# Row maxima by 32-query blocks of four heads in column tiles

## What was changed

In stacks 2 and 3 a max unit takes four heads and one block of 32 queries: four matmuls of 96 rows by 32 columns, one in each column tile, write the four quarters of one PSUM bank. Its keys are a chunk of 512, or in the diagonal chunk those up to the end of the block's tile (128, 256, 384 or 512). A stack still has 24 units, now with 9,216 columns in all where they were 12,288. Units stand only on odd steps, those of the value products, in all rounds. The maxima now lie by block and head over the partitions, so a table spreads them over columns and a product with a folding matrix takes the place of the transpose; the DMA source has 64 rows of 32 elements instead of 16 of 128 in each of its two transfers. The last stack's units take 12 steps instead of 11.

```diff
+SLOTTED = (2, 3)
+BLOCK_UNITS = [(gg, a, c) for gg in range(2) for a in range(TT) for c in range(a // 4 + 1)]
-LAST_UNITS = TT + 3
+LAST_UNITS = TT + 4
+ROWSETS = [(t, None) for t in range(NT)]
+SLOT_TABLES_STEP = 3
+def block_unit(v):
+    gg, a, c = BLOCK_UNITS[v]
+    w = OWN * SHARES * (a % 4 + 1) if c == a // 4 else CH
+    return gg, a, c, w, gg * TT + a
...
             steps = steps[:LAST_UNITS]
-            after_step[steps[-1] + 3].append(("max rows", t + 1))
+            after_step[steps[-1] + 2].append(("max rows", t + 1))
         whole, done, at = sum(width(p) + P for p in steps), 0, 0
         for p in steps:
             done += width(p) + P
+            if p % 2 == 0:
+                continue
             upto = len(items) * done // whole
...
+            pool.tensor_scalar(block_strip[:, :], kpos_row[:, :], qpos_col[:, 1:2], NEG, ALU.is_gt, ALU.mult).then_inc(s_bstrip, 1)
...
# unit_max (VectorE)
+                if t in SLOTTED:
+                    _, a, c, w, col = block_unit(v)
...
+                    dst, scores = mx[:, t, c, col:col + 1], ring_bank(x)[:, 0:w]
+                    if c == a // 4:
+                        dve.tensor_tensor_reduce(junk[:, AT[x] % RING, 0:w], scores, block_strip[:, CH - w:CH], 1.0, LOW, ALU.add,
+                                                 ALU.max, dst).then_inc(s_emptied, 1)
+                    else:
+                        dve.tensor_reduce(dst, scores, AX.X, ALU.max).then_inc(s_emptied, 1)
+                    return
...
+            def slot_tables():
+                dve.tensor_reduce(slots[:, :], ident[:, :].rearrange("p (b n) -> p b n", b=HG), AX.X, ALU.max).then_inc(s_slots, 1)
+                dve.tensor_reduce(fold[:, :], ident_b[:, :].rearrange("p (b n) -> p n b", b=HG), AX.X, ALU.max).then_inc(s_slots, 1)
+            def slotted_parts(r):
...
+                dve.tensor_tensor(out=mf[:, c0:c1], in0=mx[:, t, 0, c0:c1], in1=mx[:, t, 1, c0:c1], op=ALU.max).then_inc(s_mf, 1)
...
+                dve.tensor_tensor(out=mfx[:, e0:e1].rearrange("p (g b a) -> p g b a", b=HG, a=TT),
+                                  in0=mf[:, c0:c1].rearrange("p (g a) -> p g a", a=TT).unsqueeze(2).to_broadcast(shape),
+                                  in1=slots[:, :].unsqueeze(1).unsqueeze(3).to_broadcast(shape), op=ALU.mult).then_inc(s_mfx, 1)
...
+                dve.tensor_copy(mbx[:, at:at + n], mfx[:, e0:e1]).then_inc(s_m1, 1)
...
+                dve.tensor_tensor(out=mbx[:, at + n:at + 2 * n], in0=mfx[:, e0:e1], in1=mbx[:, at:at + n],
+                                  op=ALU.subtract).then_inc(s_mb, 1)
...
# fill (TensorE)
+                    if t in SLOTTED:
+                        gg, a, c, w, _ = block_unit(v)
+                        for b in range(HG):
+                            j = gg * HG + b
+                            m = pe.matmul(bank[b * SLOT:(b + 1) * SLOT, 0:w], qs[0:TERMS, t, j, a * OWN:(a + 1) * OWN],
+                                          ks(t)[0:TERMS, j, c * CH:c * CH + w], start=True, stop=True)
+                        m.then_inc(s_filled, 1)
+                        return
...
+                        pe.matmul(bank[0:c1 - c0, 0:OWN], mbx[:, c0:c1], fold[:, :], start=True, stop=True).then_inc(s_filled, 1)
+                    else:
+                        pe.transpose(bank[0:MROWS * HT * QT, :].bitcast(BF16)[:, 0:P], mb[:, :], ident_b[:, :]).then_inc(s_filled, 1)
```

More of the change, by code:

```diff
@@ L201, in ring_schedule @@
             at = upto
+        assert at == len(items)
     for o in range(NO):
@@ L245, in moved_upto, with block_kernel @@
     return 16 * NTERMS * (n // SB + 1)
-def block_kernel(nc, x, xq, wq, bq, wk, bk, wv, bv, wo, bo, down, rb, lb, kpos, qpos, out):
+def block_kernel(nc, x, xq, wq, bq, wk, bk, wv, bv, wo, bo, down, rb, lb, kpos, qpos, qpos_cols, out):
     with ExitStack() as ctx:
@@ L258, in block_kernel @@
         strip = sb("strip", [P, CH])
+        block_strip = sb("block_strip", [P, CH], BF16)
         k_rows = sb("k_rows", [TT + MROWS, L], BF16)
         q_rows = sb("q_rows", [TT, NQ], BF16)
-        qpos_col = sb("qpos_col", [P, 1])
+        qpos_col = sb("qpos_col", [P, 2])
         qpos_blocks = sb("qpos_blocks", [TT, OWN])
@@ L285, in block_kernel @@
         mt = sb("mt", [MROWS * HT * QT, P], BF16)
+        slots, fold = sb("slots", [P, HG]), sb("fold", [P, OWN], BF16)
+        mfx, mbx = sb("mfx", [P, HT * TT]), sb("mbx", [P, MROWS * HT * TT], BF16)
+        ms = sb("ms", [MROWS * HT * TT, OWN], BF16)
         junk = sb("junk", [P, RING, CH], BF16)
@@ L334, in block_kernel @@
         s_pool, s_vec, s_masks = sem("pool_consts"), sem("vector_consts"), sem("masks_ready")
+        s_bstrip, s_slots, s_mfx = sem("block_strip_ready"), sem("slot_tables_ready"), sem("row_max_in_slots")
         s_stat, s_aggr, s_var, s_rstd, s_ln = sem("ln_stats"), sem("ln_aggregated"), sem("ln_var_ready"), sem("ln_rstd_ready"), sem("ln_scale_and_shift_ready")
@@ L356, in block_kernel, with load_max_rows @@
         block = ctx.enter_context(nc.Block())
-        def load_max_rows(queue, t):
-            queue.wait_ge(s_emptied, EMPTIED["max rows", t])
-            n = HT * QT
+        def load_max_rows(queue, r):
+            t, h = ROWSETS[r]
+            queue.wait_ge(s_emptied, EMPTIED["max rows", r])
             for m in range(MROWS):
-                queue.dma_start(qs[MAX_ROW + m:MAX_ROW + m + 1, t, :, :].rearrange("p j l -> p (j l)"),
-                                mt[m * n:(m + 1) * n, :]).then_inc(s_mrow, 16)
+                row, n = qs[MAX_ROW + m:MAX_ROW + m + 1, t, :, :], HT * QT
+                if t in SLOTTED:
+                    n, half = HT * TT, HG * TT
+                    if h is None:
+                        source = ms[m * n:(m + 1) * n, :]
+                    else:
+                        row, source = row[:, h * HG:(h + 1) * HG, :], ms[m * half:(m + 1) * half, :]
+                else:
+                    source = mt[m * n:(m + 1) * n, :]
+                queue.dma_start(row.rearrange("p j l -> p (j l)"), source).then_inc(s_mrow, 16)
         @block.sync
@@ L394, in _ @@
             sp.dma_start(kpos_all[:, :], kpos.rearrange("(a n) -> a n", a=1).to_broadcast([TT, L])).then_inc(s_pos, 16)
-            sp.dma_start(qpos_col[:, :], qpos[0:P].rearrange("(n a) -> n a", a=1)).then_inc(s_pos, 16)
+            sp.dma_start(qpos_col[:, :], qpos_cols).then_inc(s_pos, 16)
             sp.dma_start(qpos_blocks[:, :], qpos.rearrange("(a n) -> a n", a=TT)).then_inc(s_pos, 16)
@@ L460, in _ @@
             sp.dma_start(lb_sb[:, :], lb).then_inc(s_late, 16)
-            for t in range(2, NT):
-                load_max_rows(sp, t)
+            for r in range(2, len(ROWSETS)):
+                load_max_rows(sp, r)
             for n, (i, c0, c1) in enumerate(UPS):
@@ L520, in _ @@
                     (weight_low if what == "w" else wv_low)(n)
+            pool.wait_ge(s_pos, POS)
+            pool.tensor_scalar(block_strip[:, :], kpos_row[:, :], qpos_col[:, 1:2], NEG, ALU.is_gt, ALU.mult).then_inc(s_bstrip, 1)
             for p in range(NS):
@@ L752, in unit_max @@
                 _, t, v = x
+                if t in SLOTTED:
+                    _, a, c, w, col = block_unit(v)
+                    if c == a // 4 and t == SLOTTED[0]:
+                        dve.wait_ge(s_bstrip, 1)
+                    filled(x)
+                    dst, scores = mx[:, t, c, col:col + 1], ring_bank(x)[:, 0:w]
+                    if c == a // 4:
+                        dve.tensor_tensor_reduce(junk[:, AT[x] % RING, 0:w], scores, block_strip[:, CH - w:CH], 1.0, LOW, ALU.add,
+                                                 ALU.max, dst).then_inc(s_emptied, 1)
+                    else:
+                        dve.tensor_reduce(dst, scores, AX.X, ALU.max).then_inc(s_emptied, 1)
+                    return
                 j, i, c = UNITS[v]
@@ L762, in max_parts @@
             def max_parts(t):
+                if t in SLOTTED:
+                    slotted_parts(t)
+                    return
                 n = HT * QT
@@ L770, in max_parts @@
                 dve.tensor_tensor(out=mb[:, n:2 * n], in0=mf[:, :], in1=mb[:, 0:n], op=ALU.subtract).then_inc(s_mb, 1)
+            def slot_tables():
+                dve.wait_ge(s_pool, IDENT_CONSTS)
+                dve.tensor_reduce(slots[:, :], ident[:, :].rearrange("p (b n) -> p b n", b=HG), AX.X, ALU.max).then_inc(s_slots, 1)
+                dve.tensor_reduce(fold[:, :], ident_b[:, :].rearrange("p (b n) -> p n b", b=HG), AX.X, ALU.max).then_inc(s_slots, 1)
+            def slotted_parts(r):
+                t, h = ROWSETS[r]
+                whole = h is None
+                gg0, gg1 = (0, HT // HG) if whole else (h, h + 1)
+                c0, c1, e0, e1 = gg0 * TT, gg1 * TT, gg0 * HG * TT, gg1 * HG * TT
+                n, at = e1 - e0, (0 if whole else MROWS * e0)
+                dve.wait_ge(s_emptied, EMPTIED["max unit", t, NU // 2 - 1 if h == 0 else NU - 1])
```

(38 more changed lines are left out.)

## What the kernel has to compute

```python
x = x + attention(layernorm(x))        # x: 2 x 1024 x 512, 32 heads of 16, causal
x = x + lora_moe(layernorm(x))         # 8 experts of rank 16, top 2, gates normalised

def attention(x):
    q = heads(x @ Wq.T + bq); k = heads(x @ Wk.T + bk); v = heads(x @ Wv.T + bv)
    scores = einsum('bhqd,bhkd->bhqk', q, k) / sqrt(16)
    att = softmax(where(causal, scores, -inf))
    return merge(einsum('bhqk,bhkd->bhqd', att, v)) @ Wo.T + bo
def lora_moe(x):
    probs = softmax(x @ router_w.T + router_b); topv, topi = top_k(probs, 2)
    w = scatter(topv / sum(topv), topi)
    h = einsum('nd,erd->ner', x, A) * w[:, :, None]
    return einsum('ner,eor->no', h, Bm) * 0.5
```

## Baseline

| | before |
|---|---|
| median of 3 runs | 163.62 us (163.42 to 163.67) |
| profiled execution, its own time | 163.25 us |
| its span, slowest core | 161.2 us |
| TensorE busy | 143.5 us (89%) |
| VectorE busy | 111.0 us (69%) |
| ScalarE busy | 78.5 us (49%) |
| GpSimd busy | 46.1 us (29%) |

### Profiler output for the unedited kernel

The page is one execution under the profiler, slowest core; times in us unless marked ns, Lnnn a source line. Parts: engine busy times, 40 slices in busy tenths (PEclk is TensorE's granted clock), DMA queues, the critical chain, the costliest instruction groups (busy, mean ns, idle before and its releaser), DMA issues.

```text
span 161.2 us, 3546 instructions; the slowest of 8 cores (160.1 to 161.2 us)
## 1 busy us (share of the span) xinstructions
PE 143.5 (89%) x1328; PEld 98.0 (61%) x1328; DVE 111.0 (69%) x295; ACT 78.5 (49%) x152; POOL 46.1 (29%) x110
## 2 busy tenths in 40 slices
PE   0379999999999999997999999999996999997833
PEld 0369868887567766663566656466654866674521
DVE  3898776663998969878999897979894221225452
ACT  3136887843104334123577485848673366573210
POOL 4475936720003301100042323222225220231100
PEclk9999999999999999999999999999999599999975
DMA  4799866547983444264654696000000000000003
GB/s 136 209 311 294 269 179 176 150 131 212 247 215 85 96 120 67 47 188 124 161 67 52 159 212 240 1 6 0 4 0 6 2 4 0 0 4 0 0 8 123
DMA packets 15892, 17.35 MB, mean 108 GB/s; under 512 B 2620, under 2 KB 12348, under 8 KB 15620
## 3 DMA queue, kind: packets, MB, share of 16 engines
q1 hardware_dynamic: 15876, 17.14, 40.2%
HBM read 7.93 MB, written 0.52 MB: 52 GB/s over the span
## 4 chain that ended last, share of the span: by engine, by line
PE 74%; DVE 9%; ACT 6%; DMA 5%; issue 2%; POOL 1%; SPq 1%; DVEq 0%; ACTq 0%
PE banks L963 13%; PE banks L1018 12%; PE banks L1065 12%; PE banks L1050 9%; PE banks L1022 9%; PE banks L1073 5%; DMA ks<-in_x 4%; PE banks L1025 4%; DVE junk L757 2%; PE banks L974 2%; PE banks L1111 2%; DVE mx L760 2%; ACT xh L537 1%; PE banks L924 1%; PE banks L1100 1%
## 5 line engine op out<-in xcount | busy, mean ns | idle before, releaser
L651 ACT ACTIVATE pt<-banks 128x512 f32<-128x512 f32 (+3 forms) x72 | 40.3, 601 | 22.5 <-PE banks L1050 22.4
L757 DVE CUSTOM_DVE_ANT_0 junk<-banks,strip 128x512 bf16<-128x512 f32 x64 | 42.6, 685 | 5.9 <-PE banks L963 5.8
L963 PE MATMUL banks<-ks,qs 96*128 96x512 bf16 x96 | 36.3, 387 | 1.3 <-DVE mx L760 0.8
L526 POOL TENSOR_SCALAR_AFFINE_SELECT pt<-pt 32x128 f32<-32x128 f32 x64 | 19.9, 316 | 58.5 <-ACT pt L651 57.8
L1050 PE MATMUL banks<-qs,ks 106*128 106x128 bf16 (+7 forms) x288 | 27.2, 220 | 0.9 <-DMA qs<-mt 0.7
L1050 PEld LDWEIGHTS banks<-qs,ks 106*128 106x128 bf16 x288 | 20.7, 99 | 10.8 <-issue 3.7
L1065 PE MATMUL banks<-pt,vg 128*32 128x128 f32 (+7 forms) x576 | 23.9, 283 | 1.1 <-POOL pt L526 1.1
L760 DVE TENSOR_REDUCE mx<-banks 128x1 f32<-128x512 f32 x32 | 22.0, 687 | 0.5 <-PE banks L963 0.2
L497 POOL TENSOR_TENSOR w_lo<-ks,w_hi 128x512 fp32r<-128x512 f32 x8 | 10.3, 1286 | 29.8 <-ACT w_hi L551 29.8
L963 PEld LDWEIGHTS banks<-ks,qs 96*128 96x128 bf16 x96 | 9.3, 97 | 15.6 <-DVE mx L757 5.3
L1065 PEld LDWEIGHTS banks<-pt,vg 128*32 128x32 f32 x576 | 13.3, 111 | 7.6 <-issue 2.3
(11 more groups left out here) (95 smaller groups left out, 188.3 us busy)
## 6 DMA issues: line engine op xcount, KB each, us to landing
ks<-split SPq DMA_DIRECT2D x48, 128.0 KB, 2.4
ks<-in_x SPq DMA_DIRECT2D x8, 256.0 KB, 6.5
qs<-split SPq DMA_DIRECT2D x24, 64.0 KB, 2.0
ks<-in_wk SPq DMA_DIRECT2D x4, 256.0 KB, 6.8
ks<-in_wq SPq DMA_DIRECT2D x4, 256.0 KB, 5.7
ks<-in_wv SPq DMA_DIRECT2D x1, 1024.0 KB, 9.9
wo_sb<-in_wo SPq DMA_DIRECT2D x1, 1024.0 KB, 9.3
xq_sb<-in_xq SPq DMA_DIRECT2D x2, 256.0 KB, 4.0
```

Of the source, the lines that this page charges most:

```text
L526: pool.affine_select(out=blk, in_=blk, compare_op=ALU.is_ge, fill=0.0, base=0, pattern=[[0, HG], [1, OWN]], channel_multiplier=-1).then_in ...
L651: act.activation(dst, src, ACT.Exp, scale=Q_SCALE).then_inc(s_exp, 1)
L757: dve.tensor_tensor_reduce(junk[:, AT[x] % RING, :], ring_bank(x), strip[:, :], 1.0, LOW, ALU.add, ALU.max, dst).then_inc(s_emptied, 1)
L963: pe.matmul(bank, qs[0:TERMS, t, j, i * P:(i + 1) * P], ks(t)[0:TERMS, j, c * CH:(c + 1) * CH], start=True, stop=True).then_inc(s_filled, 1)
```

## On the chip

The kernel now needs 1.0% more time.

The changed kernel took 165.51 us (median of 4 runs, 164.6 to 169.85) where the kernel before took 163.53 us. The ratio is 1.0101, 95% interval [1.0078, 1.0125]: slower by 1.0%.

What follows compares the result with a forecast made beforehand. The prediction took TensorE to set the pace from 80 to 122 us, with VectorE close behind and on the chain at 100.2 us. It summed 2.1 + 1.2 - 1.0 to about 2.2 us less: 161.5 us, range 160.0 to 163.7.

Steps and rivals of the forecast that it cites:

- the transfer's term: Start of round 3: last maxima transfer, in smaller pieces, goes from 1.76 us to perhaps 2; part of 0.8 to 1 us lost.
- The gain of TensorE's units: Stacks 2 and 3: a quarter fewer columns in 48 units gives 2.6 us, extra loads and matmuls give back 0.5 us.
- the forecast of 161.5 us: Whole kernel: about 2.2 us less, range 160.0 to 163.7; chances 0.78 faster, 0.07 within 0.2%, 0.15 slower.
- units beside value products add no change of mode: Stacks 2 and 3: the 48 units stand beside four-tile value products, so no further mode change, each about 0.15 us.
- The 1 to 1.5 us expected from VectorE at 100 us: End of stack 2: VectorE's work falls from 0.66 to about 0.5 us a unit, freeing 1 to 1.5 us.
- The 0.8 to 1 us to be lost by a later last unit: Start of round 3: last unit one step later, one more VectorE operation and smaller transfer pieces lose 0.8 to 1 us.
- The other side that it named: Units at 0.3 us: bf16 streams don't overlap or loads stay open, bunched units await banks; 166.5 us, slower chance 0.15.
- Its main sum, 2.1 + 1.2 - 1.0: Whole kernel: TensorE's units plus VectorE's stretch at 100 us minus the later start of round 3, about 2.2 us less.

## Review

### Why the prediction was wrong

**The main cause: the last transfer of row maxima ran into the fetch of one of TensorE's instruction blocks.** Round 3 of the attention can't begin before this transfer has landed. It took 1.75 to 1.78 us before and 2.48 to 3.52 us after, and in the changed kernel a 16 KB block was fetched between its issue and its landing on all eight cores, before on none. With nothing changed but 64 tiny matmuls at the idle start of TensorE's program, which move that fetch away, the changed kernel took 0.9993 of the time before [0.9969, 1.0017] instead of 1.0101, and the transfer 1.77 to 1.80 us. The same matmuls in the kernel before gave 1.0009 [0.9982, 1.0035]. The other way round, the kernel before with an edit to the source of its last transfer, after which the block met it, had the same time up to the issue and took 1.0161. So this meeting accounts for the whole 1.0%, with the clock that goes with it; without it these runs show no difference that the change makes. How it delays the transfer is seen in part: the block's packet lasts 0.88 to 1.45 us, and a last sixteenth of the transfer's packets starts when it ends.

**The size of the transfer's term failed, and its reason.** The prediction put the transfer at "perhaps 2" us, 0.24 us more than before, because the source has pieces of 64 bytes instead of 256; it took 0.7 to 1.8 us more. Pieces were not it: with 64-byte pieces and the fetch moved it takes 1.8 us, and with 256-byte pieces in the changed kernel it took 2.35 to 3.39 us. Nor was it anything of the new units: with the old units and 256-byte pieces of the kernel before, and only the places moved to odd steps, it took 2.95 to 3.37 us.

**Why the fetch fell elsewhere before** was not tried by itself; the traces offer a reason. Before, on every core, a mask operation on GpSimd, usually 0.30 us, took 1.43 us beside a 1.20 us VectorE addition; on core 7 TensorE waited 0.88 us for it, and its last value products came at 123.23 us; the block followed at 124.2 us, after the transfer. In the kernel before with only the last transfer's source cut into 64-byte pieces, whose TensorE program is that of before, the long mask operation took 0.96 us and was one later, TensorE didn't wait, and the block came before the landing. That the transfer took 1.8 us before was thus, as far as this reading goes, a matter of timing that any shift could end.

**The gain of TensorE's units: the mechanism was right, the step that failed is that it would reach round 3.** The prediction had 2.1 us net from the units' fewer columns. On the chain of waits that sets the pace the units fell from 12.3 to 9.2 us, so the four tiles do overlap, as it said, and VectorE's work for a unit fell from 0.66 to 0.55 us, where it said about 0.5. But from the first scores of round 0 to the issue of the last transfer there were 43.75 us before and 43.1 to 43.8 us after, at best 0.66 us less. In between, ScalarE's exponents came onto the chain with 5.5 us: with all units on odd steps, the score products of an even step stand bare next to those of the odd step behind it, and the next ones must wait for the exponents to free their banks. The prediction counted this move as free. The old units, put on odd steps only in the kernel before, show its price: 1.3 us more than before in that stretch. This step fails by itself: with the fetch out of the way the kernel took 0.9993 of the time before, and the forecast of 161.5 us was 0.987 of it.

**That units beside value products add no change of mode is borne out.** The new units left in the old places, between score products, made the stretch 1.3 us longer as well, with 6.0 us of waits at the changes between 128 and 32 columns against 1.8 us in the changed kernel. Each half of the change costs 1.3 us alone; together they save 0.4 us on average (43.35 against 43.75).

**The 1 to 1.5 us expected from VectorE at 100 us** came at its low end and was lost again: the chain leaves TensorE for VectorE at 101.3 us, for 0.69 us of the last unit and four operations on the maxima, to 102.98 us, where before it was there from 100.17 to 102.9 us. It is there for 1.0 us less, but counted from the start of round 0 TensorE has the chain back only 0.3 us earlier, since the waits for the exponents lie before.

**The 0.8 to 1 us to be lost by a later last unit** was mis-sized the other way: VectorE began on the last unit at 119.40 us (before 119.53), and the transfer was issued 0.3 us earlier than before. All that was lost there was lost in the transfer.

**The clock.** On the slowest core, in the 8 us from the start of round 3, the granted clock is 0.64 where it was 0.79, a mix of the levels 1.2 and 2.4 GHz, after TensorE had stood for 3.7 us instead of 0.7 us; on the other seven it is 0.79. From landing to the end, cores take 34.7 us at a mean clock of 0.995, 35.9 us at 0.985, 37.1 us at 0.973 and 37.7 us at 0.964. Over all cores of the runs in the ratios the mean clock is 0.970 to 0.975 in the five kernels with the long transfer and 0.980 to 0.984 in the three with the short one. In the first 8 us of round 3 it is under 0.70 in 15 of the 40 core records with the long transfer, where TensorE had stood for 2.6 to 3.7 us, and in none of the 24 others, where it had stood for 0.6 to 1.9 us. The prediction had no term for it. With the fetch moved the transfer is 0.7 to 1.8 us shorter from core to core and the kernel 1.8 us shorter; how much of that comes by way of the clock was not separated.

**The other side that it named**, units at 0.3 us for want of overlap, with 166.5 us, did not happen: on the chain a new unit costs 0.18 us (8.5 us for 48). That sum was off too, as 48 x 0.08 us are 3.8 us, and with 1.0 us for the later unit they give 168.4 us. The slow side came by a way that the prediction hadn't named. Its main sum, 2.1 + 1.2 - 1.0, is 2.3 us and not 2.2, which changes nothing.

### What to carry to other kernels

A transfer of a few kilobytes for which the whole core waits is worth checking against the fetches of instruction blocks: look in the DMA view whether one lies between issue and landing, and compare all cores before believing in the size of its pieces. Moving the fetches moves them everywhere, so a control with the same shift is needed, and its other stretches have to be looked at too. Work that is taken off the busiest engine helps only where the next limit is further away: here the filler between two score products was hiding the exponents. When a change has two halves, run each alone; one may exist only to pay for the other.

### What the runs showed of the hardware that was not expected

- A block of 16 KB for TensorE's instructions, fetched between issue and landing of a transfer of two times 4 KB, makes it 2.35 to 3.64 us long (40 core records) where it is 1.75 to 1.80 us without one (24 core records). The block is one packet of 0.88 to 1.45 us, and the last sixteenth of the transfer's packets starts within 0.1 us of its end; the landing then follows after 1.0 to 1.3 us instead of 0.3 to 0.4 us, for which no run shows a reason. The Trainium skill, Runtime: NRT & Kernel Launch, under Instruction fetch mechanics, has the refill in blocks of 16 KiB (256 instructions) through a DMA queue of the sequencer's own, with its cost mostly hidden. The 10 packets with 0.16 MB before agree on the size; on the cost the measurements differ, as it wasn't hidden from the transfer, nor always from TensorE.
- TensorE stopped for up to 1.50 us in the middle of a group of matmuls, for nothing that the profile shows; the 12 stops of this kind ended 1.3 to 1.6 us after the end of a block's packet.
- 64 matmuls of two columns at the idle start of a program moved the fetch of the changed kernel by 2.1 to 5.1 us more than 100 us later: on core 0 from 121.4 to 118.9 us.
- Transfers of 64 and of 256 bytes a piece, 4 KB each, take the same time where no block meets them: 1.77 to 1.80 and 1.75 to 1.78 us.
- A mask operation of 0.30 us on GpSimd took 1.43 us beside a VectorE addition over 1024 columns, on all eight cores of the kernel before.
